# A graph network layer on one core: edge attributes loaded in eight transfers a chunk, with rows of 2 KB, in place of four with rows of 4 KB

**Profile.** The page is one execution under the profiler, slowest core; times in us unless marked ns, Lnnn a source line. Parts: engine busy times, 40 slices in busy tenths (PEclk is TensorE's granted clock), DMA queues, the critical chain, the costliest instruction groups (busy, mean ns, idle before and its releaser), DMA issues.

```text
span 1060.1 us, 21443 instructions
## 1 busy us (share of the span) xinstructions
PE 983.2 (93%) x7970; PEld 703.3 (66%) x7970; DVE 914.3 (86%) x1407; ACT 786.9 (74%) x1739; POOL 742.3 (70%) x747
## 2 busy tenths in 40 slices
PE   3999999999969999999999999999999999999940
PEld 3799999999945556666555666655666556665530
DVE  6668888888778999999999999998999999999910
ACT  4789999999865777777777777687677877777630
POOL 4578887777763788777567766677777777777554
PEclk9999999999979999999999999999999999999985
DMA  8789999999875777777778777778777887777422
GB/s 289 272 321 371 370 369 366 361 362 356 329 240 168 212 223 219 198 205 208 213 198 222 205 207 195 205 219 209 191 204 205 211 220 213 197 203 208 95 28 25
DMA packets 96356, 246.83 MB, mean 233 GB/s; under 512 B 13375, under 2 KB 42847, under 8 KB 96253
## 3 DMA queue, kind: packets, MB, share of 16 engines
q1 hardware_dynamic: 58524, 213.16, 57.4%
q0 software_dynamic: 37728, 32.30, 19.8%
HBM read 165.19 MB, written 80.22 MB: 231 GB/s over the span
## 4 chain that ended last, share of the span: by engine, by line
PE 26%; DMA 21%; POOL 16%; issue 7%; DVE 1%; ACT 0%; POOLq 0%; DVEq 0%; ACTq 0%
DMA out<-msg,row_i 21%; POOL out L715 13%; PE psum L356 9%; PE psum L307 6%; PE psum L393 4%; POOL xg L709 3%; PE psum L377 2%; PE psum L340 2%; PE psum L383 1%; PE psum L367 1%; PE psum L362 1%; DVE prod L689 1%; PE psum L359 0%; DVE prod L698 0%; POOLq L64 0%
## 5 line engine op out<-in xcount | busy, mean ns | idle before, releaser
L715 POOL DMA_INDIRECT out<-msg,row_i x196 | 319.7, 1631 | 172.2 <-DMA out<-msg,row_i 107.8
L689 DVE TENSOR_TENSOR prod<-psum,attr 128x2048 f32<-128x2048 f32 x147 | 331.6, 2283 | 16.8 <-PE psum L307 12.6
L356 PE MATMUL psum<-prod,w_sb 128*32 128x512 f32 x1372 | 306.2, 597 | 0.4 <-DVE prod L698 0.4
L709 POOL DMA_INDIRECT xg<-h_rows,dst_all x188 | 210.1, 1117 | 58.7 <-issue 57.0
L272 PE MATMUL psum<-prod 128*128 128x160 f32 x1568 | 232.7, 302 | 2.0 <-DVE prod L606 2.0
L272 PEld LDWEIGHTS psum<-prod 128*128 128x128 f32 x1568 | 219.4, 193 | 2.4 <-DVE prod L606 2.4
L356 PEld LDWEIGHTS psum<-prod,w_sb 128*32 128x32 f32 x1372 | 80.2, 110 | 153.8 <-issue 141.4
L435 ACT ACTIVATE prod<-prod,nbias,rstd 128x160 f32<-128x160 f32 x392 | 171.3, 515 | 2.0 <-POOL nbias L736 2.0
L698 DVE TENSOR_TENSOR prod<-psum,attr 128x3072 f32<-128x3072 f32 x49 | 164.1, 3349 | 0.0
L743 POOL TENSOR_TENSOR prod<-prod,bu_all 128x1280 f32<-128x1280 f32 x49 | 142.9, 2915 | 9.7 <-ACT prod L435 9.5
L535 ACT ACTIVATE msg<-psum 128x324 f32<-128x324 f32 x98 | 40.7, 440 | 119.3 <-DMA out<-msg,row_i 73.1
(11 more groups left out here) (78 smaller groups left out, 1436.0 us busy)
## 6 DMA issues: line engine op xcount, KB each, us to landing
attr<-attr_t SPq DMA_DIRECT2D x196, 512.0 KB, 4.1
prod<-x SPq DMA_DIRECT2D x48, 640.0 KB, 6.2
h_rows<-prod SPq DMA_DIRECT2D x48, 640.0 KB, 4.2
out<-prod SPq DMA_DIRECT2D x48, 640.0 KB, 4.7
src_row<-src_rows SPq DMA_DIRECT2D x49, 256.0 KB, 5.0
out<-msg,row_i POOLq DMA_INDIRECT x196
xg<-h_rows,dst_all POOLq DMA_INDIRECT x188
prod<-wu_top_blocks SPq DMA_DIRECT2D x1, 640.0 KB, 7.0
```

Source lines behind the costliest of these rows:

```text
L356: mm = nc.tensor.matmul(bank[4][64 * h:64 * h + 32, :], w[:, 32 * h:32 * h + 32], p, start=(m == 0), stop=(m == 6))
L689: nc.vector.tensor_tensor(p_v[s][:, i], bank[far + i % 2].unsqueeze(1).unsqueeze(1).broadcast_to([P, 2, 2, CHUNK]), attr[:, s, 0:2 + i:1 + ...
L709: nc.gpsimd.indirect_dma_start(out=xg[:, k % NXG, t], out_offset=None, in_=table, in_offset=bass.IndirectOffsetOnAxis(ap=dst_all[:, TPC * ...
L715: nc.gpsimd.indirect_dma_start(out=out, out_offset=bass.IndirectOffsetOnAxis(ap=row_i[:, k % NMSG, t:t + 1], axis=0), in_=msg[:, k % NMSG, ...
```

**Starting point.**

| what | value |
|---|---|
| median of three runs | 1057.0 us |
| profiled execution: its own time, its span | 1061.92 us, 1060.1 us |
| busy share: TensorE, VectorE, ScalarE, GpSimd | 93%, 86%, 74%, 70% |
| DMA queue q1 (issued by SyncE), q0 (indirect), share of the 16 engines | 57.4%, 19.8% |
| chain that ended last: TensorE, DMA, GpSimd | 26%, 21%, 16% |
| attribute transfers: number, size, median from issue to landing | 196, 512 KB, 4.1 us |
| wait of VectorE for an attribute transfer, 400 to 1000 us | none listed |

**Task.**

```python
h = jnp.maximum(_layernorm(x), 0.0)
# tensor product of the gathered node and the edge's attributes
xs, xv = _split(h[dst], 64, 32);  es, ev = _split(edge_attr, 8, 8)
s1 = einsum('ea,eb,abc->ec', xs, es, W1);    s2 = einsum('eai,ebi,abc->ec', xv, ev, W2)
v1 = einsum('ea,ebi,abc->eci', xs, ev, W3);  v2 = einsum('eai,eb,abc->eci', xv, es, W4)
tp = concat(s1 + s2, v1 + v2)                # each with its scale
agg = segment_sum(tp @ Wm + bm, src, 50000)
out = x + h + concat(h, agg) @ Wu + bu
```

**Modification.** Each of the four transfers of a chunk's attributes becomes two: one for each column block `j`. A transfer then writes one row of 2 KB into each of 128 partitions (256 KB), where it wrote one of 4 KB (512 KB). Each semaphore gets two increments of 16 for a chunk, and VectorE waits for 32 where it waited for 16.

```diff
                     if k >= 2:
                         sp.wait_ge(product, STEPS * (k - 2) + (5, 7)[min(kind, 1)])
-                    sp.dma_start(attr[:, s, kind].rearrange("p j e -> p (j e)"),
-                                 attr_t[k, :, 2 * CHUNK * kind:2 * CHUNK * (kind + 1)].unsqueeze(0).broadcast_to([MUL1, 4, 2 * CHUNK])
-                                 ).then_inc(attr_in[s][kind], 16)
+                    for j in range(2):
+                        at = CHUNK * (2 * kind + j)
+                        sp.dma_start(attr[:, s, kind, j], attr_t[k, :, at:at + CHUNK].unsqueeze(0).broadcast_to([MUL1, 4, CHUNK])
+                                     ).then_inc(attr_in[s][kind], 16)
...
-                    dve.wait_ge(attr_in[s][0], 16 * (k // 2 + 1))
+                    dve.wait_ge(attr_in[s][0], 32 * (k // 2 + 1))
...
-                        dve.wait_ge(attr_in[s][1 + i], 16 * (k // 2 + 1))
+                        dve.wait_ge(attr_in[s][1 + i], 32 * (k // 2 + 1))
```

**Estimate beforehand.** The prediction took VectorE and the scatter-adds slowed by attribute loads to bound the edge stage together. Smaller packets would save 80 x 0.2 = 16 us, so 1057 - 16 = 1041 us, range 1016 to 1068 us.

**Outcome.** New time over old: 1.0162, so slower.

The changed kernel took 1074.9 us (median of five runs, 1066.0 to 1077.6), the kernel before 1057.0 us beside it: a ratio of 1.0162, 95% interval 1.0105 to 1.022, so it is slower by about 17 us. The profiled execution has a span of 1069.6 us. Executions of one kernel lie up to some 3.5% apart here, so every ratio and its interval is taken over the fast runs alone (a run more than 1.5% above the kernel's fastest is left out), while a median is that of all runs.

The account below looks back on a forecast made before the run.

Parts of the forecast that it names:

- What bounds the stage: Edge stage: VectorE, busy 98.66 then 94.65 of 100 us, and the chain of scatter-adds slowed by attribute loads, close together.
- 2.1 us a pair: Scatter-adds in the edge stage: what attribute loads cost each pair, 5.4 to 5.7 us against 3.4 us, over some 80 pairs.
- twice the issues have room on SyncE: SyncE: eight issues in place of four add about 2.4 us a chunk, which fits in a period of 14.3 us.
- the turns: DMA engines: scatter packets alternate with attribute packets, so halved packets halve each wait; up to half of 2.1 us could go.
- 0.2 us a pair: Scatter pairs: the saving counted on, 80 x 0.2 = 16 us, since the same bytes must still pass.
- The load on the engines hardly grows: DMA engines: cost goes nearly by bytes, about 97 ns for a 2 KB packet against about 185 ns for 4 KB ones.
- The other side: Attribute loads: turns don't follow packets; doubled packets and completions add 0.25 us a pair, 20 us, 1077 us; slower: chance 0.32.
- The cap on the gain: Edge stage: gain at most near 40 us, where VectorE alone would set the pace and the scatter backlog would be gone.

**Why the prediction was wrong.**

The main cause: rows of 2 KB cost the DMA engines more time than the same bytes in rows of 4 KB, and the rounds of scatter-adds, which set the end, pay for it. A packet is one row, or with 4 bytes the completion of a transfer on one engine. By the packet records of the whole run a 4 KB packet took 194.6 ns on average and two of 2 KB 2 x 101.9 = 203.8 ns; the medians, 159 ns and 2 x 84 = 168 ns, put 9 ns on every pair. Where these 9 ns come from can be read off the same queue: the median packet of 4 bytes took 9 ns, of 512 bytes 27, of 2 KB 84, of 4 KB 159 and of 5 KB 196 ns, which is 9 ns a packet and 36.6 ns for each 1000 bytes. So within these sizes a packet costs about 9 ns beside what its bytes cost, and two packets pay it twice. With the completions and the load of the source rows (eight 2 KB packets an engine a chunk in both kernels) the loads of a chunk took 7.42 us of a mean engine where they had taken 7.05 us. That is 0.37 x 49 = 18 us over the kernel, and the kernel went from 1057.0 to 1074.9 us, by the ratio 17 us (1.0162, interval 1.0105 to 1.022).

Three runs bear this out. Eight transfers of 256 KB that kept rows of 4 KB, spread over all partitions, needed 7.06 us an engine a chunk and left the time alone (1.0006, interval 0.9952 to 1.006). Four transfers in rows of 4 KB with a fifth that brought useless rows needed 7.42 us, as the change does, and were as slow as it (1.0165, interval 1.0079 to 1.0251), with only 6% more data packets. And half of the bytes with as many packets as before needed 4.51 us and ended at 1034.9 us, where the kernel without these loads ends too (1034.5 us).

The rounds show it too. A round is a pair of scatter-adds; its second scatter's time is taken from its start to its landing, and the last two columns are means over the pairs that start between 330 and 980 us of the profiled executions:

| kernel | loads, us an engine a chunk | second scatter, us | period of a pair, us |
|---|---|---|---|
| before | 7.05 | 4.91 | 7.55 |
| changed: eight transfers, rows of 2 KB | 7.42 | 5.12 | 7.70 |
| eight transfers, rows of 4 KB, every other partition | 7.06 | 4.91 | 7.55 |
| four transfers and a fifth that nothing reads | 7.42 | 5.13 | 7.70 |
| half of the bytes | 4.51 | 3.83 | 7.15 |

At 7.15 us a pair the rounds follow the compute.

Point by point:

- What bounds the stage was read rightly. The prediction had VectorE and the scatter-adds close together, with the attribute loads costing the scatters. With the loads left out, the pairs took the compute's pace of 7.15 us and VectorE was busy 98.7%. The size, 2.1 us a pair, was too large: it came from pairs on the chain of waits, which took longer than most. Over all pairs the second scatter took 4.91 us beside the loads against 3.4 us alone, 1.5 us.
- That twice the issues have room on SyncE was right: eight transfers with rows of 4 KB cost nothing.
- The step that failed is the turns: "each now waits for one half as long; up to half of the 2.1 us could go", of which 0.2 us a pair was counted on. Nothing went. While a pair's second scatter was in flight, the packets of SyncE's queue took 2.57 us of a mean engine, where it had been 2.31 us, the scatter itself took 5.12 in place of 4.91 us, and the period of the pairs rose from 7.55 to 7.70 us. The evidence for turns was the difference between scatters beside loads and scatters alone (5.5 and 3.4 us), and that difference says only that both share the engines; engine time explains it as well.
- "The load on the engines hardly grows" was the term put at nothing. The prediction's own figures, 97 ns for a 2 KB packet and 185 ns for a 4 KB one, give a growth of 2 x 97 / 185, which is 5%, and that is near what the whole run shows (203.8 against 194.6 ns). That they came so near is luck. Both were means of mixed packets: the 196 of the one stretch were 127 of 2 KB (96 ns), 41 of 4 KB (159 ns) and 28 completions (9 ns), and the 349 of the other 318 of 4 KB (202 ns) and 31 completions. Sorted by size, these two short stretches would have had 2 x 96 = 192 ns against 202 ns, a gain. And a growth of 5% was then treated as nothing, but where the engines' time lies on the path, 5% of 6.2 us is 0.3 us in every chunk.
- The other side that the prediction named (the doubled packets lengthen the loads by 0.25 us a pair, 1077 us) is what happened, at 0.15 us a pair by the period of the pairs and 0.18 us by half of a chunk's 0.37 us. It had been given a chance of 0.32, and the range ended at 1068 us.
- The cap on the gain, "near 40 us", was too large: without these loads the kernel took 1034.5 us, a gain of 26 us (0.974).

The Trainium skill (DMA: Bandwidth & Descriptors, "Why small descriptors are slow (HBM only)") has a fixed overhead of about 3 cycles a packet beside 32 bytes a cycle. An estimate by that page is 2 x (64 + 3) = 134 cycles for two rows of 2 KB against 131 for one of 4 KB, 2.3% more. The trace agrees in direction and gives more: 5.7% by the medians.

What stays open: that added engine time passes into the kernel's time about one for one is seen in two kernels, not in general, and only roughly there. The profiled executions of the changed kernel and of the one with the useless fifth transfer had 17 to 18 us more engine time and a span only 9.5 and 10.5 us longer; the 17 us of the changed kernel come from the repeated runs, and those of the kernel with the fifth transfer differ by 11 us in the medians and by 1.65% in the ratio. When eight transfers of 4 KB rows each covered one half of the partitions, the loads needed 8.69 us a chunk, 1.6 us more than before, and the kernel lost 33 us, not 80. When four transfers brought two separate rows of 2 KB to each partition, they needed 8.87 us and it lost 137 us. When in a pair's flight the loads fall may play a part; no run isolated it.

**What to carry to other kernels.**

Where rounds of dependent transfers set the end, other traffic counts by its time on the DMA engines, even where nobody waits for its data: take the queue's share times the span, or the mean packet by size over the whole stage, and multiply a difference of a few per cent by the number of rounds before calling it nothing. Rows of 4 KB were worth keeping over 2 KB here, while eight transfers a chunk in place of four were free as long as each was spread evenly over all 128 partitions. To test a theory of contention, add useless traffic of the same engine time in another form.

**What the runs showed of the hardware that was not expected.**

- The same 4 KB rows took 240 ns on average when each transfer covered one half of the partitions, and 194.5 ns when it covered every other one: 3% of the kernel's time by the choice of partitions alone.
- One transfer with two separate rows of 2 KB for each partition landed after 9.4 us and made the kernel 12% slower; eight transfers with one such row each cost 1.6%.
- On the chain of waits the last landing of a scatter came 3.4 us after its issue began with nothing beside it, before and after the change, and 4.3 to 7.9 us after it beside the loads.
- The median packet of SyncE's queue took 9 ns and 36.6 ns for each 1000 bytes, from 4 bytes (9 ns) to 5 KB (196 ns). The mean lay above it where transfers met: 194.6 ns for 4 KB, with a median of 159 ns.
- Halving the bytes of these loads gave as much as taking them away: 1034.9 and 1034.5 us.
